# Picks on one-hot matmuls: a table of two float32r pieces and 32-bit masks in place of three bf16 pieces and 16-bit masks

## What was changed

The node table becomes two float32r tiles: ScalarE writes `x_high` (the f32 value, written as float32r) and VectorE subtracts it from the value, in four parts, into `x_low`. The masks are written as float32r too, from the same 16-bit operands. A pick takes 8 x 2 = 16 matmuls. The second ScalarE copy of the table and one VectorE subtraction of it go.

```diff
--- before.py
+++ after.py
@@ -7,6 +7,7 @@
 P = 128
 F32 = mybir.dt.float32
 BF16 = mybir.dt.bfloat16
+F32R = mybir.dt.float32r
 I32 = mybir.dt.int32
 I16 = mybir.dt.int16
 ALU = mybir.AluOpType
@@ -66,6 +67,10 @@
 
 PICK_STEPS = {1: (0, 0, 3), 2: (0, 3, 5), 3: (0, 5, 8), 4: (1, 0, 2), 5: (1, 2, 6), 6: (1, 6, 8),
               7: (2, 0, 5), 0: (2, 5, 8)}
+
+
+
+LOW_PARTS = 4
 
 PIECES = 3
 
@@ -143,9 +148,8 @@
         sh_slot = [sb(f"sh_slot{s}", [P, LOAD, TILES, 4]) for s in range(2)]
         rows = sb("rows", [P, UNROLL, TILES, ROW])
 
-        x_high = sb("x_high", [P, LOWS, highs, ROW], BF16)
-        x_mid = sb("x_mid", [P, LOWS, highs, ROW], BF16)
-        x_low = sb("x_low", [P, LOWS, highs, ROW], BF16)
+        x_high = sb("x_high", [P, LOWS, highs, ROW], F32R)
+        x_low = sb("x_low", [P, LOWS, highs, ROW], F32R)
         key_const = sb("key_const", [P, LOWS, P], I16)
         high_const = sb("high_const", [P, highs], I32)
         pick_nodes = sb("pick_nodes", [P, picks], I32)
@@ -153,7 +157,7 @@
         is_high = sb("is_high", [P, picks, highs], BF16)
         node_slot = [sb(f"node_slot{j}", [P, P], I16) for j in range(PICKS)]
         key_row = sb("key_row", [P, P], I16)
-        masks = [sb(f"masks{j}", [P, LOWS, P], BF16) for j in range(PICKS)]
+        masks = [sb(f"masks{j}", [P, LOWS, P], F32R) for j in range(PICKS)]
         picked_terms = sb("picked_terms", [P, ROW, highs])
 
         hidden = [sb(f"hidden{s}", [P, 2, P]) for s in range(2)]
@@ -439,14 +443,14 @@
 
                 if low_0 == 0:
                     at_least(pe, pick_multiplied, k - 1)
-                    pe.wait_ge(table_split, 4)
+                    pe.wait_ge(table_split, 1 + LOW_PARTS)
                     pe.wait_ge(masks_built, k)
                 for low in range(low_0, low_1):
                     some = -(-(n_nodes - low * P) // KEYS)
-                    for q, table in enumerate((x_high, x_mid, x_low)):
+                    for q, table in enumerate((x_high, x_low)):
                         mm = pe.matmul(pick_ps[:, 0:some * ROW], masks[j][:, low, :],
                                        table[:, low, 0:some, :].rearrange("p h c -> p (h c)"),
-                                       start=low == 0 and q == 0, stop=low == LOWS - 1 and q == PIECES - 1)
+                                       start=low == 0 and q == 0, stop=low == LOWS - 1 and q == 1)
                 if low_1 == LOWS:
                     mm.then_inc(picked, 1)
 
@@ -587,20 +591,15 @@
                             scale_rows(i, u + 1, tiles(u + 1, last))
                         if not slow:
                             one_hot(i, u)
-                        if first and u == 0:
-                            act.wait_ge(table_split, 2)
-                            act.activation(table(x_mid), x_rest, ACT.Copy).then_inc(table_split, 1)
 
                 iterations(act, step)
-
-            def table(piece):
-                return piece[:, :, :, :].rearrange("p a h c -> p (a h c)")
 
             act.wait_ge(consts_in, 16 * 6)
             relu(0, 0)
             scale_rows(0, 0)
             act.wait_ge(table_in, 16)
-            act.activation(table(x_high), x_rest, ACT.Copy).then_inc(table_split, 1)
+            act.activation(x_high[:, :, :, :].rearrange("p a h c -> p (a h c)"), x_rest,
+                           ACT.Copy).then_inc(table_split, 1)
             act.wait_ge(zeroed, 4)
             act.wait_ge(flag_ready, 1)
             flag = act.value_load(general[0:1, 0:1], min_val=0, max_val=1)
@@ -757,10 +756,15 @@
                                   ALU.mult).then_inc(msg_ready, 1)
                 return node
 
-            def subtract_piece(piece, to, done):
-                dve.wait_ge(table_split, done)
-                dve.tensor_tensor(to, x_rest, piece[:, :, :, :].rearrange("p a h c -> p (a h c)"),
-                                  ALU.subtract).then_inc(table_split, 1)
+            def split_table():
+                dve.wait_ge(table_split, 1)
+                some = table_cols // LOW_PARTS
+                for k in range(LOW_PARTS):
+                    part = slice(k * some, (k + 1) * some)
+                    dve.tensor_tensor(x_low[:, :, :, :].rearrange("p a h c -> p (a h c)")[:, part],
+                                      x_rest[:, part],
+                                      x_high[:, :, :, :].rearrange("p a h c -> p (a h c)").bitcast(F32)[:, part],
+                                      ALU.subtract).then_inc(table_split, 1)
 
             def first_masks(i, k, j):
 
@@ -811,7 +815,6 @@
 
             def picks_after(i, u, first, last):
                 if first and u == 0:
-                    subtract_piece(x_mid, x_low[:, :, :, :].rearrange("p a h c -> p (a h c)"), 3)
                     first_masks(0, 1, 0)
                 if u == 0 and not last:
                     last_masks(0)
@@ -915,7 +918,7 @@
                     accumulate(n_iters - 1, tail - 1, first_node(n_iters - 1, tail - 1))
 
             find_highs()
-            subtract_piece(x_high, x_rest, 1)
+            split_table()
             dve.wait_ge(acc_zeroed, 2)
             dve.wait_ge(flag_ready, 1)
             flag = dve.value_load(general[0:1, 0:1], min_val=0, max_val=1)
```

## What the kernel has to compute

```python
def _L0_gnn_ref(node_attr, edge_index, edge_sh, edge_feat, W1, b1, W2, b2, si_w0, si_w1):
    h = jax.nn.relu(edge_feat @ W1 + b1)
    w = (h @ W2 + b2).reshape(e, 4, MUL, MUL)
    w_000, w_011, w_101, w_110 = (w[:, 0], w[:, 1], w[:, 2], w[:, 3])
    s = node_attr[:, :MUL]
    v = node_attr[:, MUL:].reshape(n, MUL, 3)
    src, dst = (edge_index[0], edge_index[1])
    s_e = s[src]
    v_e = v[src]
    sh0 = edge_sh[:, 0]
    sh1 = edge_sh[:, 1:4]
    m0 = ALPHA * (jnp.einsum('ei,eio->eo', s_e * sh0[:, None], w_000) + C110 * jnp.einsum('eim,em,eio->eo', v_e, sh1, w_110))
    m1 = ALPHA * (jnp.einsum('ei,em,eio->eom', s_e, sh1, w_011) + jnp.einsum('eim,eio->eom', v_e * sh0[:, None, None], w_101))
    out0 = jax.ops.segment_sum(m0, dst, num_segments=n)
    out1 = jax.ops.segment_sum(m1.reshape(e, MUL * 3), dst, num_segments=n).reshape(n, MUL, 3)
    out0 = out0 + SI_SCALE * (s @ si_w0)
    out1 = out1 + SI_SCALE * jnp.einsum('nim,io->nom', v, si_w1)
    return jnp.concatenate([out0, out1.reshape(n, MUL * 3)], axis=-1)
x = _layernorm(x + _L0_gnn_ref(...), axis=-1)
```

## Baseline

| | before |
|---|---|
| time, median of 3 | 3668.43 us (3667.53 to 3669.06) |
| the profiled execution's own time | 3666.69 us |
| its span | 3664.9 us |
| TensorE busy | 3337.5 us (91%), weight loads 1690.2 us (46%) |
| VectorE busy | 3300.7 us (90%) |
| ScalarE busy | 2173.6 us (59%) |
| GpSimd busy | 2698.4 us (74%) |
| granted TensorE clock | 0.996 |

### Profiler output for the unedited kernel

One profiled execution on the slowest core, in us unless ns is written; L12 is line 12 of the kernel. 1 busy time (PEld: TensorE's weight loads), 2 busy tenths in 40 slices (PEclk: granted clock), 3 DMA queues, 4 the chain that ended last, 5 costly groups with the idle time before them and its releaser, 6 DMA issues.

```text
span 3664.9 us, 99635 instructions
## 1 busy us (share of the span) xinstructions
PE 3337.5 (91%) x25837; PEld 1690.2 (46%) x25837; DVE 3300.7 (90%) x8557; ACT 2173.6 (59%) x8626; POOL 2698.4 (74%) x2838
## 2 busy tenths in 40 slices
PE   5999999999999999999999999999999999999997
PEld 2444444444444444444444444444444444444443
DVE  7989998989999999999999999999999999999997
ACT  4656555656565656556556565655656565656565
POOL 7777777777777777777777777777777777777772
PEclk9999999999999999999999999999999999999999
DMA  4111111111111111111111111111111111111111
GB/s 114 32 32 32 32 32 32 32 33 32 32 32 32 32 33 32 32 32 32 32 32 30 32 32 32 32 32 32 32 32 32 32 32 32 32 32 32 32 32 35
DMA packets 222632, 125.39 MB, mean 34 GB/s; under 512 B 147743, under 2 KB 196852, under 8 KB 222196
## 3 DMA queue, kind: packets, MB, share of 16 engines
q0 software_dynamic: 90688, 46.61, 9.5%
q1 hardware_dynamic: 131924, 78.55, 8.3%
HBM read 123.32 MB, written 1.60 MB: 34 GB/s over the span
## 4 chain that ended last, share of the span: by engine, by line
PE 56%; DVE 21%; issue 15%; DVEq 7%; DMA 0%; SPq 0%; ACT 0%; ACTq 0%
PE pick_ps L447 28%; PE hid_ps L408 8%; DVE win_sum L848 7%; PE w_ps L423 7%; PE win_ps L434 6%; DVEq L854 5%; PE win_ps L464 4%; DVE v_sh L718 3%; DVE prod L734 3%; PE w_ps L417 3%; DVE prod L744 2%; DVE rows L796 2%; DVE sum_s L751 1%; DVE prod_s L723 1%; DVE picked_terms L787 1%
## 5 line engine op out<-in xcount | busy, mean ns | idle before, releaser
L390 POOL DMA_INDIRECT rows<-x_rows_dram,src_slot x2834 | 2698.2, 952 | 910.6 <-issue 847.4
L560 ACT ACTIVATE inputs<-rows,sh_slot 128x32 f32<-128x32 f32 x3125 | 744.0, 310 | 479.9 <-DVE rows L796 475.6
L548 ACT ACTIVATE hidden<-hid_ps,b_sb 128x256 f32<-128x256 f32 x782 | 364.0, 465 | 986.8 <-PE hid_ps L408 983.3
L423 PE MATMUL w_ps<-w_sb,hidden 64*128 64x256 f32 x6250 | 804.6, 377 | 0.2
L447 PE MATMUL pick_ps<-x_high,masks 128*128 128x384 bf16 (+1 forms) x2328 | 774.8, 333 | 1.2
L447 PE MATMUL pick_ps<-x_mid,masks 128*128 128x384 bf16 (+1 forms) x2328 | 766.9, 329 | 0.0
L447 PE MATMUL pick_ps<-x_low,masks 128*128 128x384 bf16 (+1 forms) x2328 | 766.9, 329 | 0.0
L734 DVE TENSOR_TENSOR prod<-w_ps,inputs 128x768 f32<-128x768 f32 x782 | 740.0, 946 | 0.0
L567 ACT ACTIVATE dist<-cst,dst_sb 128x32 f32<-128x32 f32 x3125 | 739.2, 310 | 0.0
L434 PE MATMUL win_ps<-prod,onehot 128*32 128x360 f32 x6250 | 637.3, 479 | 10.3 <-DVE prod L754 6.6
L423 PEld LDWEIGHTS w_ps<-w_sb,hidden 64*128 64x128 f32 x6250 | 603.0, 189 | 61.5 <-ACT hidden L548 1.0
(11 more groups left out here) (68 smaller groups left out, 2446.6 us busy)
## 6 DMA issues: line engine op xcount, KB each, us to landing
feat_slot<-feat_dram SPq DMA_DIRECT2D x196, 256.0 KB
rows<-x_rows_dram,src_slot POOLq DMA_INDIRECT x2834, 2.4
node_slot<-pick_keys_dram SPq DMA_DIRECT2D x292, 32.0 KB
sh_slot<-sh_dram SPq DMA_DIRECT2D x196, 32.0 KB
src_slot<-src_dram SPq DMA_DIRECT2D x196, 8.0 KB
y_sb<-x_table_dram SPq DMA_DIRECT2D x1, 1664.0 KB, 11.1
dst_sb<-dst_dram SPq DMA_DIRECT2D x1, 1568.0 KB, 6.7
first_sb<-dst_first_dram SPq DMA_DIRECT2D x1, 1568.0 KB, 10.5
```

What stands on the lines that cost most here:

```text
L390: pool.indirect_dma_start(out=rows[:, u, t, :], out_offset=None, in_=x_rows, in_offset=bass.IndirectOffsetOnAxis(ap=src_slot[u // LOAD][:, ...
L423: mm = pe.matmul(w_ps[u % 2][:, t, :], hidden[u % 2][at:at + HALF, t % 2, :], w2_sb[at:at + HALF, :], start=False, stop=t % 2 == 1 or t == ...
L560: op = act.activation(inputs[u % 2][:, t, 0:ROW], rows[:, u, t, :], ACT.Copy, scale=sh_slot[u // LOAD][:, u % LOAD, t, 0:1])
```

## Expected

TensorE and VectorE were taken to bound the kernel by waiting for each other. From 3668 us, plus 155 for wider masks, less 247 of VectorE's waits, came 3576, with a few us of waits left 3580 us; range 3430 to 3625.

## Measured

Faster: a run takes 0.65% less time than it did.

| | before | after |
|---|---|---|
| time, median | 3668.1 us | 3644.53 us (3641.66 to 3646.98) |
| ratio | | 0.9935, 95% interval 0.9918 to 0.9952 |
| profiled execution: time, span | 3666.69, 3664.9 us | 3641.66, 3639.4 us |
| TensorE busy | 3337.5 us | 3113.7 us |
| VectorE busy, idle | 3300.7, 364.2 us | 3444.0, 195.4 us |

The kernel is 24 us faster, where 88 were forecast. The first fence is from the page of after: the chain that ended last.

What follows compares the result with a forecast made beforehand.

Steps and rivals of the forecast that it cites:

- VectorE is then the limit: Whole kernel: once TensorE is relieved, VectorE with slower masks sets the time, 3668 + 155 - 247 = 3576 us.
- What bounds the kernel before: Middle 400 us: TensorE busy 369, VectorE 363, each waiting for the other; work taken from TensorE is worth at most VectorE's waits.
- Fewer matmuls: Picks on TensorE: 8 of 24 matmuls go, float32r taking one pass at bf16's rate; about 390 us less in 291 picks.
- Wide masks: Mask halves on VectorE: 32-bit output slows each from 426 to 692 ns, 155 us more over 583 halves.
- booked waits: VectorE's waits for TensorE, 147.8 us for finished picks and 98.8 us for the turned window, all expected to go.
- masks that keep their pace: VectorE's masks stay as fast despite the wide output: about 3425 to 3440 us, chance one in five.
- The upper rival: Picks on TensorE: float32r matmul takes two passes, 0.33 us, adding about 380 us: about 4000 us; chance of slower overall 0.12.

## Looking back

### Why the prediction was wrong: the third engine had next to no slack

**The main cause.** The change was forecast at 3580 us and took 3644.53. The step that failed is "VectorE is then the limit": the prediction weighed TensorE against VectorE and had no term for GpSimd, whose gathers set the time after the change. The change took away so much of what TensorE and VectorE waited for each other that GpSimd became the limit, and GpSimd was only some 50 us away from being it before: with the products of the table's third piece left out, which relieves TensorE alone, the kernel before took 3616.94 us and no less. GpSimd gathers 2834 tiles, one after another. A gather is busy for 945 ns and 0.30 us pass before the next, so one starts every 1.25 us, and 2834 of them need about 3540 us. With 3 us ahead of the first, the 60 us by which single gathers last longer and 34 us behind the last one that is some 3638 us, the span after the change (3639.4). With 97 gathers left out of the changed kernel it took 3534.33 us, 110 us less; with the same gathers left out of the kernel before, nothing changed (3666.73 beside 3667.37 us). That pair shows that the limit moved from TensorE and VectorE to GpSimd with the change.

**What bounds the kernel before: right, but incomplete.** The prediction said that TensorE and VectorE hold each other up. They did: leaving out 97 gathers there changed nothing, leaving out a third of the picks' matmuls took 51 us off, and mask instructions of 696 ns put 33 us on. It then took the larger of these two as the next limit and never looked at the third. GpSimd's busy share of 74% looks like a quarter of slack. It was under 2% of the time: 44 us of waits among the gathers and 21 us of backlog behind the last. The page's group for the gathers has 2698.2 us busy and 910.6 us idle before them, 847.4 of it "issue", and these sum to 3609 us of a span of 3665. A gap of 0.30 us before each of 2834 gathers is 850 us by itself. That row, read as a pace and not as a share, gives 3540 us for the gathers; with 3 us ahead of the first, the 23 us that single ones lasted longer even then and 34 us behind the last one it comes to 3600, above the forecast. The Trainium skill's page "Perfetto Trace Analysis", in "Identifying the Most-Contended Engine", calls the engine with the highest occupancy the most contended one and counts GpSimd among those for which occupancy is a fair measure of how close they are to their limit. The trace disagrees: after the change GpSimd set the end at 75% busy beside VectorE's 95%, and the measurement decides.

**Fewer matmuls: the mechanism right, the saving put too high.** A float32r matmul was taken as one pass at bf16's rate. It is one pass: the 384-column matmuls start every 0.17 to 0.18 us, against 0.16 us in bf16, and the first of a group starts 0.28 to 0.30 us ahead of the second (bf16: 0.18 us, at 416 columns). TensorE's busy time fell by 224 us, not by the 390 that were forecast (six and two matmuls at 0.16 and 0.18 us are 384 us in 291 picks); with two bf16 pieces it falls by 347 us. A load of float32r weights takes 188 ns in place of 97 for bf16; what part of the 123 us between the two these loads make was not tried. The 123 us have no price here, as TensorE no longer sets the time: two bf16 pieces with 16-bit masks (the third piece's products left out) took 3616.94 us, two float32r pieces with mask instructions of the same length took 3614.89.

**Wide masks: right in size, and they act twice.** 692 ns were forecast and 694 measured, and VectorE's busy time rose by 143 us. The Trainium skill's page "VectorE: DVE Perf Modes", in "The perf-mode tier table", has `tensor_tensor` at 2x for bf16 and at 1x for fp32; the trace agrees, and shows that it is enough if the output is 32 bits wide (694 ns) or one of the two inputs (696 ns), with 16-bit operands otherwise. What the prediction did not see is that a longer mask instruction also lengthens gathers. With the mask instructions of the changed kernel shortened from 694 to 429 ns it took 3614.89 us, 30 us less, and 27 us of that are gathers that lasted less long. The 139 us by which VectorE itself was relieved did not come off the time.

**VectorE as the limit: its time was put too high.** The sum had VectorE's limit at 3576 us: the time before, plus the wider masks, less its 247 us of booked waits for TensorE. When gathers are taken out of the way (97 left out) the changed kernel takes 3534 us, with 3426.7 us of work (17 us less than with all gathers) and 105 us of idle time. Before the change VectorE idled for 364 us; the booked waits were only a part of what disappears when TensorE is no longer the slower partner.

**The range and the rivals.** The lower part of the range stood for masks that keep their pace; that rival was out. The upper rival, a float32r matmul in two passes, was out as well: the starts lie 0.17 to 0.18 us apart and not 0.33. (Its price, 380 us on top of 3668, makes 4048 us and not about 4000.) The case that came about, another engine a few per cent behind, had no place in the sum, and so the range ended 20 us below the measured time.

### What to carry to other kernels

- Before work is taken from the engines that wait for each other, work out the pace of every other engine that repeats one instruction: distance from start to start times the count, plus start and tail. A share of busy time hides an issue gap: GpSimd at 74% busy had a stream of gathers 3606 us long in a span of 3665, with 44 us of waiting beyond the regular gaps in it.
- A list of who waits for landed DMAs tells which side sets the pace: none for gathered rows before, 1094 us after. A saving on one engine is worth no more than the distance to the next limit: a third of the picks' matmuls left out took 347 us off TensorE and 51 us off the time.
- Removing a small part of the suspected engine's work from both kernels, before and after, is a cheap test: 0 us and 110 us for the same 97 gathers.

### What the runs showed of the hardware

A gather of GpSimd that starts while VectorE runs a mask instruction (two operands in SBUF, one output in SBUF) lasts longer by nearly what is left of that instruction. From the timeline of the changed kernel:

```profile
463.28 0.94 POOL L394 DMA_INDIRECT rows<-x_rows_dram,src_slot  x1 [0.30 <-issue]
...
464.39 0.69 DVE L780 TENSOR_TENSOR masks<-key_row,key_const 128x512 fp32r<-128x512 int16 x1
464.53 1.37 POOL L394 DMA_INDIRECT rows<-x_rows_dram,src_slot  x1 [0.30 <-issue]
```

The mask ended at 465.08 us, 0.55 us into the gather, which took 0.43 us more than its neighbour. With wide masks in the kernel before, the same is seen with a mask at 1002.09 us:

```profile
1001.07 0.94 POOL L390 DMA_INDIRECT rows<-x_rows_dram,src_slot  x1 [0.30 <-issue]
...
1002.09 0.69 DVE L776 TENSOR_TENSOR masks<-key_row,key_const 128x512 bf16<-128x512 int16 x1
...
1002.32 1.27 POOL L390 DMA_INDIRECT rows<-x_rows_dram,src_slot  x1 [0.30 <-issue]
```

Where the mask begins behind the gather's start, or is nearly over by then, the gather keeps its length, as here in the changed kernel:

```profile
459.51 0.95 POOL L394 DMA_INDIRECT rows<-x_rows_dram,src_slot  x1 [0.30 <-issue]
...
460.22 0.69 DVE L780 TENSOR_TENSOR masks<-key_row,key_const 128x512 fp32r<-128x512 int16 x1
...
460.76 0.97 POOL L394 DMA_INDIRECT rows<-x_rows_dram,src_slot  x1 [0.30 <-issue]
```

The Trainium skill's "GPSIMD Engine Reference", section 1, "Specifications", says that GpSimd shares its SBUF interfaces with VectorE, with contention from instructions in a two-port mode or with two SBUF inputs; the traces agree for two SBUF inputs. Added up over a run, gathers beyond the median cost 23 us in the kernel before and 60 us in the changed one, 33 us in the latter with its mask instructions at 429 ns. The sum depends on where masks and gathers meet: with wide masks in the kernel before it was 99 us, and cost nothing there, since GpSimd did not set the time.

The mask is not alone in this. In the kernel before, the subtraction that makes the table's last piece, also of two SBUF operands, has 3.05 us left when a gather starts, and the gather takes 2.93 us more than 945 ns:

```profile
45.98 3.62 DVE L762 TENSOR_TENSOR x_low<-y_sb,x_mid 128x3328 bf16<-128x3328 f32 x1 [0.29 <-ACT x_mid L592]
...
46.55 3.87 POOL L390 DMA_INDIRECT rows<-x_rows_dram,src_slot  x1 [0.30 <-issue]
```

A VectorE instruction with one operand in PSUM does not do it, though it is longer than a mask. In the changed kernel:

```profile
461.50 0.95 DVE L733 TENSOR_TENSOR prod<-w_ps,inputs 128x768 f32<-128x768 f32 x1
...
462.03 0.94 POOL L394 DMA_INDIRECT rows<-x_rows_dram,src_slot  x1 [0.30 <-issue]
```

Over the whole trace of the changed kernel, 257 gathers began while a mask instruction ran and took 53 us more in all than 945 ns each; 1153 began while VectorE ran one of its three products with `w_ps` (in PSUM), and none of these took over 0.01 us more. That two SBUF operands cause the delay is read from how the instructions lie in time, and from the change of the masks' length; masks made without two SBUF operands were not tried.
